# Moving the products of R's powers with the input matrix ahead, in a fused layer-norm and graph-ODE kernel

## The chip, the cores and the metric

One Trainium2 chip; the program runs on 8 cores (two dies of four), each on two of the sixteen batches, with no communication. The metric is device time in microseconds of the slowest core. TensorE (PE) multiplies, PE's weight loads are PEld, VectorE is DVE, ScalarE is ACT, GpSimd is POOL, and SyncE (SP) issues all transfers.

## The reference

```python
h = relu(layernorm(x))                      # x: 16 x 512 x 128
x0 = h
h = x0 @ fc_in_w.T + fc_in_b
alph = sigmoid(alpha_train)[:, None]
w_eff = w * clip(d, 0, 1) @ w.T
dt = 1 / 8
for _ in range(8):
    ax = adj @ h                            # adj: 512 x 512
    f = alph * 0.5 * (ax - h) + h @ w_eff - h + x0
    h = h + dt * f
out = x + h
```

## The kernel before

The Euler step is h <- L h + h R + dt x0, with L = dt/2 diag(alph) adj plus a diagonal, and R = dt w_eff. Because L acts on the nodes and R on the features, eight steps are a polynomial in L and R, and the kernel evaluates it by four giant steps with L squared. What it needs are:

- R's powers 1 to 8 (`R`, 128 x 9 x 128), made by three doublings: `powers_of_r` on TensorE (L360), copied out by VectorE (L543, the first two) and ScalarE (L297, L304).
- L and its transpose, and L2T, the transpose of L squared (`L2T`), summed in four PSUM banks (`ps_acc`) block by block. Every fp32 operand of these products is split into a high part in the fp32r format and a low part (`_hi` by ScalarE, `_lo` by VectorE, L536), and each product is made of three of them. `transpose_l(k)` (L384) makes column k of the transpose; `l2_high_part` (L392) and `l2_low_parts` (L397, L400) add block k for k = 0, 1, 2; `l2_last` (L349 to L351) adds the last block once the others are in.
- C, the coefficients of x0: sums of binomial factors times R's powers, plus binomial factors times FR, the products of the input matrix fc with R's powers (`add_c` L651, `add_fr` for FR). FR was made by `fr(0)` and `fr(1)` (L370), 512 columns each, for powers 1 to 4 and 5 to 8.
- G, products of the bias with R's powers (`make_g` L442), which ScalarE copies out of PSUM with binomial factors (`g_whole` L291).
- The layer norm: VectorE's statistics (L574), ten small GpSimd operations and ScalarE's `std` (L312) between them, VectorE's reciprocal (L707), a Newton step on GpSimd (L209 to L215), and the normalisation: batch 0 by VectorE (L580), batch 1 by ScalarE. TensorE transposes the result (`transpose_x0`, L413).
- After that the first S (x0 times fc transposed), Z = L x0, q (C's terms), and four giant steps of L2T, all on TensorE with splits between.

The order is written by hand, engine by engine, and engines meet by semaphores; each engine executes strictly in its order. Warm-up matmuls (`warm_up`, L355) of bf16 zeros fill TensorE's time: `WARM_UP` = 22 at the start, and `FILL_R` behind each step of R's powers. SyncE issues all loads in one queue: `columns`, adj's first column, its first row, the second shell, `matrices` (fc and fc transposed), the remaining shells, x for both batches, and the bias rows. `columns` holds alpha, d, the bias column and w transposed; R and the gate wait for it.

Of the kernel before, what the change touches and what calls it, by code (L numbers as in the profile page):

```python
# [33 lines left out]
P = 128  # L34
# [3 lines left out]
GIANT = STEPS // 2  # L38

WARM_UP = 22  # L40
FILL_R = (4, 4, 4)


def shell_blocks(t_count):
# [1 line left out]
    return [[(r, s) for r in range(s, t_count)] + [(s, c) for c in range(s + 1, t_count)] for s in range(t_count)]  # L46


def build(nc, x0_rows, x1_rows, adj_column0, adj_row0, adj_shell1, adj_shell2, adj_shell3, columns, matrices, fc_b, out):
    x_rows, adj_shells = [x0_rows, x1_rows], [None, adj_shell1, adj_shell2, adj_shell3]  # L50
    T, D = x0_rows.shape[1:]
    NB = len(x_rows)
    N = T * P
    assert D == P and N == 512 and NB == 2 and columns.shape[1] == T + 2 + P
    shells = shell_blocks(T)
    shell_start = [sum(len(b) for b in shells[:s]) for s in range(T)]

    with ExitStack() as ctx:
        def sb(name, shape, dt=F32):
            return ctx.enter_context(nc.sbuf_tensor(name, shape, dt))  # L60
# [7 lines left out]
        def sem(name):  # L68
            return ctx.enter_context(nc.semaphore(name))
# [1 line left out]

        xs = sb("xs", [P, NB, T, D])
        adj_sb = sb("adj_sb", [P, T * T, P])
        cols = sb("cols", [P, T + 2 + P])
        mats = sb("mats", [P, 2, P])
        b_rows = sb("b_rows", [P, P])
        alpha_sb, d_col, b_col, wT = cols[:, 0:T], cols[:, T:T + 1], cols[:, T + 1:T + 2], cols[:, T + 2:T + 2 + P]
        fc_sb, fcT = mats[:, 0, :], mats[:, 1, :]


        ident, dt_ident = sb("ident", [P, P]), sb("dt_ident", [P, P])
# [14 lines left out]
        R = sb("R", [P, STEPS + 1, P])  # L96
# [17 lines left out]
        x0T = sb("x0T", [P, NB, N])  # L114
# [8 lines left out]
        ps_acc = banks("ps_acc", T)  # L123
# [3 lines left out]
        ps_fr = [ps_tp[0], ps_tp[1]]  # L127
        ps_x0T = [ps_st[0], ps_st[1]]
        ps_q = ps_step[1]
        ps_g = [ps_tp[0], ps_acc[1]]  # L130
        ps_z = [ps_st[0], ps_acc[0]]


        cols_in, mats_in, b_in, row_in = sem("cols_in"), sem("mats_in"), sem("b_in"), sem("row_in")
        shell_in, x_in = [sem(f"shell_in{s}") for s in range(T)], [sem(f"x_in{b}") for b in range(NB)]

        ones_set, warm_set, zeros_set, ident_set, dt_ident_set = (
# [25 lines left out]
        @block.sync  # L163
        def _(sp):
            sp.dma_start(cols[:], columns).then_inc(cols_in, 16)
            sp.dma_start(adj_sb[:, 0:T, :], adj_column0).then_inc(shell_in[0], 16)
            sp.dma_start(adj_sb[:, T:2 * T - 1, :], adj_row0).then_inc(row_in, 16)
            for s in range(1, T):
                lo, hi = shell_start[s], shell_start[s] + len(shells[s])
                sp.dma_start(adj_sb[:, lo:hi, :], adj_shells[s]).then_inc(shell_in[s], 16)  # L170
                if s == 1:
                    sp.dma_start(mats[:], matrices).then_inc(mats_in, 16)
            for b in range(NB):
                sp.dma_start(xs[:, b], x_rows[b]).then_inc(x_in[b], 16)
            sp.dma_start(b_rows[:], fc_b.partition_broadcast(P)).then_inc(b_in, 16)
            for t in range(T):
                sp.wait_ge(y_set, t + 1)
                sp.dma_start(out[:, t], y[:, t]).then_inc(stored, 16)
            sp.wait_ge(stored, 16 * T)
# [167 lines left out]
        def _(pe):  # L347
# [5 lines left out]
            def warm_up(count):  # L353
                for _ in range(count):
                    nc.tensor.matmul(ps_acc[T - 1][:, 0:P], warm[:], warm[:], start=True, stop=True)  # L355

            def powers_of_r(n, by, lo, hi):

                pe.wait_ge(R_set, n)
                nc.tensor.matmul(ps_tp[1][:, 0:(hi + 1 - lo) * P], R[:, by, :], R[:, lo:hi + 1, :],  # L360
                                 start=True, stop=True).then_inc(R_done, 1)

            def fr(n):

                if n:
                    pe.wait_ge(R_set, 4)
                else:
                    pe.wait_ge(mats_in, 16)
                    pe.wait_ge(G_set, 1)
                nc.tensor.matmul(ps_fr[n][:], fc_sb, R[:, 1 + 4 * n:5 + 4 * n, :], start=True, stop=True).then_inc(FR_done, 1)  # L370

            def transpose_l(k):

                pe.wait_ge(L_dve_set, k + 1)
                if k < T - 1:
                    pe.wait_ge(L_col_set, k + 1)
                if k:
                    pe.wait_ge(L_row0_set, 1)
                if k > 1:
                    pe.wait_ge(L_row_set, k - 1)  # L380
                if k >= 2:
                    pe.wait_ge(LT_lo_set, k - 1)
                for r in range(T):
                    ins = nc.tensor.transpose(ps_st[k % 2][:, r * P:(r + 1) * P], L[:, r, k, :], ident[:])  # L384
                ins.then_inc(LT_done, 1)
# [8 lines left out]
            def l2_low_parts(k):  # L394
                pe.wait_ge(LT_lo_set, k + 1)
                for m in range(T):
                    nc.tensor.matmul(ps_acc[m][:], L_hi[:, k, m, :], LT_lo[:, k, :], start=False, stop=False)  # L397
                pe.wait_ge(L_lo_set, k + 1)
                for m in range(T):
                    nc.tensor.matmul(ps_acc[m][:], L_lo[:, k, m, :], LT_hi[:, k, :], start=False, stop=False)  # L400
# [25 lines left out]

            def first_s(b):

                pe.wait_ge(mats_in, 16)
                pe.wait_ge(x0T_set, b + 1)  # L430
                pe.wait_ge(FR_used, b + 1)
                for t in range(T):
                    ins = nc.tensor.matmul(ps_tp[b][:, t * D:(t + 1) * D], x0T[:, b, t * P:(t + 1) * P], fcT, start=True, stop=True)  # L433
                ins.then_inc(S4_done, 1)

            def make_g(n):

                if n:
                    pe.wait_ge(R_set, 4)
                    pe.wait_ge(L2T_lo_set, 2)  # L440
                pe.wait_ge(b_square_set, 1)
                nc.tensor.matmul(ps_g[n][:], b_square[:], R[:, 1 + 4 * n:5 + 4 * n, :], start=True, stop=True).then_inc(G_done, 1)  # L442
# [49 lines left out]
            nc.tensor.matmul(ps_tp[1][:, 0:P], wTd[:], wT, start=True, stop=True).then_inc(R_done, 1)  # L492
            warm_up(FILL_R[0])
            powers_of_r(1, 1, 1, 1)
            warm_up(FILL_R[1])
            powers_of_r(2, 2, 1, 2)
            warm_up(FILL_R[2])
            pe.wait_ge(ident_set, 1)
            transpose_l(0)
            powers_of_r(3, 4, 1, 4)  # L500
            make_g(0)
            l2_high_part(0)
            transpose_l(1)
            l2_low_parts(0)
            transpose_l(2)
            l2_high_part(1)
            l2_low_parts(1)
            transpose_l(3)
            l2_high_part(2)
            l2_low_parts(2)  # L510
            fr(0)
            fr(1)
            transpose_x0(0)
            l2_last(0)
            transpose_x0(1)
# [18 lines left out]
        def _(dve):  # L534
# [32 lines left out]
            def lt_low(k):  # L567
                dve.wait_ge(LT_hi_set, k + 1)
                lo_part(LT_lo[:, k, :], ps_st[k % 2][:], LT_hi[:, k, :]).then_inc(LT_lo_set, 1)

            def statistics(b):
                dve.wait_ge(x_in[b], 16)
                for t in range(T):
                    ins = nc.vector.bn_stats(stats[:, b * T + t, :], xs[:, b, t, :])  # L574
                return ins
# [58 lines left out]
            def r_terms(k, most):  # L634

                return [(k, R[:, j, :], DT * comb(k + j, k)) for j in range(1, min(most, STEPS - 1 - k) + 1)]

            def in_turn(*lists):
                return [term for n in range(max(map(len, lists))) for terms in lists for term in terms[n:n + 1]]
# [4 lines left out]
            def add_c(terms):  # L644

                for k, matrix, factor in terms:
                    if k in last_of_k:
                        dve.wait_ge(C_chain, last_of_k[k])
                    c_k = C[:, k % 2, GIANT - 1 - k // 2, :]
                    so_far = c_k if k in last_of_k else dt_ident[:]  # L650
                    nc.vector.scalar_tensor_tensor(c_k, matrix, factor, so_far, ALU.mult, ALU.add).then_inc(C_chain, 1)  # L651
                    added[0] += 1
                    last_of_k[k] = added[0]
# [37 lines left out]
            lt_low(0)  # L691
            make_l(1)
            l_low(0)
            dve.wait_ge(dt_ident_set, 1)
            dve.wait_ge(R_set, 2)
            add_c(in_turn(r_terms(0, 2), r_terms(1, 1)))
            make_l(2)
            statistics(0)
            lt_low(1)
            l_low(1)  # L700
            make_l(3)
            statistics(1).then_inc(ln_chain, 1)
            add_c(r_terms(3, 4))
            lt_low(2)
            l_low(2)
            dve.wait_ge(std_set, 1)
            nc.vector.reciprocal(rstd0[:], std[:]).then_inc(ln_chain, 1)  # L707
            lt_low(3)
            l_low(3)
            dve.wait_ge(ln_chain, 11)  # L710
            normalize(0)
            add_fr(0)
            add_fr(1)
            x0T_low(0)
            x0T_low(1)
# [85 lines left out]
```

## Time and profile before

| | us |
|---|---|
| Times of two runs (median 72.61) | 71.85, 73.37 |
| Profiled execution, its own time | 71.85 |
| Its span (slowest core, 0) | 70.1 |
| Spans of the eight cores | 69.5 to 70.1 |
| PE busy | 65.5 (93%) |
| DVE busy | 50.0 (71%) |
| ACT busy | 27.9 (40%) |
| POOL busy | 8.8 (12%) |

The busy share says that TensorE is nearly always at work, but it is an average over filler, products that bound the time, and products that wait; where the time is decided is read from the waits and from the timeline of each engine. The span counts from the first to the last instruction of a core; the rest of the time lies around it.

### The profile page before, as it was taken

Reading aid. Unit: us, or ns where it says so; the run is one execution under the profiler, and the core shown is the slowest. Engines: PE = TensorE matmul, PEld = TensorE weight load, DVE = VectorE, ACT = ScalarE, POOL = GpSimd, SP = SyncE. Lnnn points to the kernel's source line nnn. Section 1 sums busy time; section 2 is a strip of 40 time slices with the busy share of each in tenths; the row PEclk is TensorE's granted clock in tenths of the full one; section 3 lists DMA queues with packets and bytes.
Section 4 is the critical chain, followed back from the end, with each engine's and each line's share of the span. In section 5 each row is a group of like instructions: output and inputs, shape, how many; then the busy total and the mean of one; then the engine's idle time right before and its main releaser. Section 6 shows DMA issues by size and latency. Waiting matters only on the chain.

```text
span 70.1 us, 1129 instructions; the slowest of 8 cores (69.5 to 70.1 us)
## 1 busy us (share of the span) xinstructions
PE 65.5 (93%) x402; PEld 56.1 (80%) x402; DVE 50.0 (71%) x137; ACT 27.9 (40%) x68; POOL 8.8 (12%) x27
## 2 busy tenths in 40 slices
PE   4999999999959999999999999999999999999940
PEld 4986487888618898778999878787899999999930
DVE  1435799994399699999999998589772850880440
ACT  5754579934935990692162002022020620440000
POOL 5180000085300000000000004124040000000000
PEclk9999999999999999999999999999999999999999
DMA  0969960000000000000000000000000000000062
GB/s 1 168 79 272 304 195 32 5 9 0 0 5 0 0 0 0 0 0 0 0 0 0 9 0 0 0 0 0 0 0 0 0 9 0 0 0 0 0 206 94
DMA packets 2021, 2.43 MB, mean 35 GB/s; under 512 B 224, under 2 KB 1504, under 8 KB 2016
## 3 DMA queue, kind: packets, MB, share of 16 engines
q1 hardware_dynamic: 2016, 2.36, 13.1%
q8 instruction: 3, 0.05, 0.3%
q14 instruction: 2, 0.02, 0.1%
HBM read 1.84 MB, written 0.52 MB: 34 GB/s over the span
## 4 chain that ended last, share of the span: by engine, by line
PE 66%; DVE 12%; DMA 8%; POOL 3%; ACT 3%; issue 2%; SPq 1%; DVEq 0%
PE ps_acc L351 11%; PE ps_acc L349 11%; PE ps_acc L350 11%; DMA adj_sb<-adj_row 8%; PE ps_tp L351 5%; PE ps_tp L350 5%; PE ps_tp L349 5%; PE ps_st L351 4%; PE ps_st L350 4%; PE ps_st L349 4%; DVE L_lo L536 3%; PE ps_tp L433 3%; DVE stats L574 2%; DVE LT_lo L536 2%; ACT centered L314 2%
## 5 line engine op out<-in xcount | busy, mean ns | idle before, releaser
L285 ACT ACTIVATE S_hi<-S 128x256 fp32r<-128x256 f32 x12 | 5.0, 418 | 20.4 <-DVE S L627 20.4
L351 PE MATMUL ps_acc<-S_hi,L2T_lo 128*128 128x256 f32 x32 | 9.1, 283 | 0.0
L349 PE MATMUL ps_acc<-S_hi,L2T_hi 128*128 128x256 f32 x32 | 9.0, 282 | 0.0
L350 PE MATMUL ps_acc<-S_lo,L2T_hi 128*128 128x256 f32 x32 | 9.0, 280 | 0.0
L536 DVE TENSOR_TENSOR S_lo<-S,S_hi 128x256 fp32r<-128x256 f32 (+1 forms) x14 | 7.0, 506 | 0.3 <-ACT S_hi L285 0.3
L219 POOL TENSOR_TENSOR xq<-q,xs 128x256 f32<-128x256 f32 x4 | 2.9, 735 | 30.3 <-DVE q L617 30.3
L651 DVE SCALAR_TENSOR_TENSOR C<-R,C 128x128 f32<-128x128 f32 x25 | 6.1, 286 | 0.3
L350 PEld LDWEIGHTS ps_acc<-S_lo,L2T_hi 128*128 128x128 f32 x32 | 6.1, 190 | 0.0
L349 PEld LDWEIGHTS ps_acc<-S_hi,L2T_hi 128*128 128x128 f32 x32 | 6.0, 188 | 0.0
L351 PEld LDWEIGHTS ps_acc<-S_hi,L2T_lo 128*128 128x128 f32 x32 | 6.0, 187 | 0.0
L355 PE MATMUL ps_acc<-warm 128*128 128x128 bf16 x34 | 4.1, 297 | 1.0 <-DVE warm L669 1.0
L355 PEld LDWEIGHTS ps_acc<-warm 128*128 128x128 bf16 x34 | 3.6, 142 | 1.3 <-DVE warm L669 1.0
L351 PE MATMUL ps_tp<-S_hi,L2T_lo 128*128 128x256 f32 x16 | 4.5, 283 | 0.0
L627 DVE TENSOR_TENSOR S<-ps_acc,q 128x256 f32<-128x256 f32 x6 | 2.6, 426 | 2.8 <-PE ps_acc L351 2.6
L351 PE MATMUL ps_st<-S_hi,L2T_lo 128*128 128x256 f32 x16 | 4.5, 283 | 0.0
L349 PE MATMUL ps_st<-S_hi,L2T_hi 128*128 128x256 f32 x16 | 4.5, 282 | 0.0
L349 PE MATMUL ps_tp<-S_hi,L2T_hi 128*128 128x256 f32 x16 | 4.5, 282 | 0.0
L350 PE MATMUL ps_st<-S_lo,L2T_hi 128*128 128x256 f32 x16 | 4.5, 280 | 0.0
L350 PE MATMUL ps_tp<-S_lo,L2T_hi 128*128 128x256 f32 x16 | 4.5, 280 | 0.0
L536 DVE TENSOR_TENSOR LT_lo<-ps_st,LT_hi 128x512 fp32r<-128x512 f32 x4 | 2.7, 686 | 1.5 <-ACT LT_hi L256 1.4
L617 DVE TENSOR_TENSOR q<-ps_acc,B 128x512 f32<-128x512 f32 x4 | 2.8, 688 | 1.3 <-PE ps_acc L351 1.3
L392 PE MATMUL ps_acc<-LT_hi,L_hi 128*128 128x512 f32 x12 | 3.5, 415 | 0.0
(151 smaller groups left out, 166.1 us busy)
## 6 DMA issues: line engine op xcount, KB each, us to landing
xs<-x_rows SPq DMA_DIRECT2D x2, 256.0 KB, 6.8
out<-y SPq DMA_DIRECT2D x4, 128.0 KB, 1.8
adj_sb<-adj_shell SPq DMA_DIRECT2D x1, 320.0 KB, 6.1
adj_sb<-adj_column SPq DMA_DIRECT2D x1, 256.0 KB, 4.5
adj_sb<-adj_row SPq DMA_DIRECT2D x1, 192.0 KB, 5.7
adj_sb<-adj_shell SPq DMA_DIRECT2D x1, 192.0 KB, 6.4
mats<-matrices SPq DMA_DIRECT2D x1, 128.0 KB, 5.9
cols<-columns SPq DMA_DIRECT2D x1, 67.0 KB, 1.9
```

The source lines that it names most:

```text
L219: nc.gpsimd.tensor_tensor(xq[:, t], q[:, t, :, GIANT - 1, :], xs[:, :, t, :], ALU.add).then_inc(xq_set, 1)
L285: nc.scalar.activation(S_hi[(s + 1) % 2][:, t], S[:, t], ACT.Copy).then_inc(S_hi_set, 1)
L349: nc.tensor.matmul(o, a[0], b[0], start=start, stop=False)
L350: nc.tensor.matmul(o, a[0], b[1], start=False, stop=False)
L351: return nc.tensor.matmul(o, a[1], b[0], start=False, stop=stop)
L355: nc.tensor.matmul(ps_acc[T - 1][:, 0:P], warm[:], warm[:], start=True, stop=True)
L392: nc.tensor.matmul(ps_acc[m][:], L_hi[:, k, m, :], LT_hi[:, k, :], start=(k == 0), stop=False)
L433: ins = nc.tensor.matmul(ps_tp[b][:, t * D:(t + 1) * D], x0T[:, b, t * P:(t + 1) * P], fcT, start=True, stop=True)
L536: return nc.vector.tensor_tensor(lo, full, hi.bitcast(F32), ALU.subtract)
L617: nc.vector.tensor_tensor(q[:, t, b].rearrange("p j d -> p (j d)"), ps_q[n % 4][:], B[:, t], ALU.add).then_inc(q_set, 1)
L627: nc.vector.tensor_tensor(S[:, t], step_rows(s, t), q[:, t, :, s, :], ALU.add).then_inc(S_set, 1)
L651: nc.vector.scalar_tensor_tensor(c_k, matrix, factor, so_far, ALU.mult, ALU.add).then_inc(C_chain, 1)
```

## The change

fc moves into `columns` (128 columns more per row), and the tensor behind the second shell holds only fc transposed. FR of the powers 1 to 4 is made in three pieces (`early_fr`): powers 1 and 2 each behind the next power's product, powers 3 and 4 together behind the last. The fillers go from 4, 4, 4 to 5, 1, 6. G's first half, which shared that place and a PSUM bank with FR, moves behind the second block of L squared, into the other bank. On VectorE, the statistics of batch 1 stand right behind those of batch 0; the C terms of R's powers stand later; FR's first C terms and the normalisation stand ahead of the last two splits of L.

```diff
-FILL_R = (4, 4, 4)
+FILL_R = (5, 1, 6)
...
-        mats = sb("mats", [P, 2, P])
+        cols = sb("cols", [P, T + 2 + 2 * P])
+        fcT = sb("fcT", [P, P])
...
-        ps_g = [ps_tp[0], ps_acc[1]]
+        ps_g = [ps_tp[1], ps_acc[1]]
...
+            def high_fr():
+
+                pe.wait_ge(G_set, 1)
+                nc.tensor.matmul(ps_fr[1][:], fc_sb, R[:, 5:9, :], start=True, stop=True).then_inc(FR_done, 1)
+
+            def early_fr(lo, hi):
+
+                pe.wait_ge(cols_in, 16)
+                pe.wait_ge(R_set, min(hi, 3))
+                ins = nc.tensor.matmul(ps_fr[0][:, (lo - 1) * P:hi * P], fc_sb, R[:, lo:hi + 1, :], start=True, stop=True)
+                if hi == 4:
+                    ins.then_inc(FR_done, 1)
...
             powers_of_r(1, 1, 1, 1)
+            early_fr(1, 1)
             warm_up(FILL_R[1])
             powers_of_r(2, 2, 1, 2)
+            early_fr(2, 2)
             warm_up(FILL_R[2])
             pe.wait_ge(ident_set, 1)
             transpose_l(0)
             powers_of_r(3, 4, 1, 4)
-            make_g(0)
+            early_fr(3, 4)
             l2_high_part(0)
             transpose_l(1)
             l2_low_parts(0)
             transpose_l(2)
             l2_high_part(1)
             l2_low_parts(1)
+            make_g(0)
             transpose_l(3)
             l2_high_part(2)
             l2_low_parts(2)
-            fr(0)
-            fr(1)
+            high_fr()
```

TensorE between the first product (wTd, `L492`) and the first product of L squared, before and then as changed; `ps_tp` takes R's powers, G and FR, `warm` is a filler:

```order
L492 MATMUL ps_tp<-cols,wTd 128x128
L355 MATMUL ps_acc<-warm 128x128 x4
L360 MATMUL ps_tp<-R 128x128
L355 MATMUL ps_acc<-warm 128x128 x4
L360 MATMUL ps_tp<-R 128x256
L355 MATMUL ps_acc<-warm 128x128 x4
L384 MATMUL ps_st<-ident,L 128x128 x4
L360 MATMUL ps_tp<-R 128x512
L442 MATMUL ps_tp<-R,b_square 128x512
```

```order
L496 MATMUL ps_tp<-cols,wTd 128x128
L355 MATMUL ps_acc<-warm 128x128 x5
L360 MATMUL ps_tp<-R 128x128
L372 MATMUL ps_tp<-R,cols 128x128
L355 MATMUL ps_acc<-warm 128x128
L360 MATMUL ps_tp<-R 128x256
L372 MATMUL ps_tp<-R,cols 128x128
L355 MATMUL ps_acc<-warm 128x128 x6
L388 MATMUL ps_st<-ident,L 128x128 x4
L360 MATMUL ps_tp<-R 128x512
L372 MATMUL ps_tp<-R,cols 128x256
```

The G product of 512 columns left this place for one behind the second block, ahead of the last transposes of L; three pieces of FR (L372) came, and the number of fillers in the three groups is 12 as before.

VectorE from L_lo of block 0 to the C terms of FR, before and then as changed (`ps_st1` and `ps_st0` tell LT_lo of blocks 1, 2 and 3 apart, in this order):

```order
L651 SCALAR_TENSOR_TENSOR C<-R,C 128x128
L551 SCALAR_TENSOR_TENSOR L<-adj_sb,gate,diag_blocks 128x128
L574 BN_STATS stats<-xs 128x6 x4
L536 TENSOR_TENSOR LT_lo<-ps_st1,LT_hi 128x512
L536 TENSOR_TENSOR L_lo<-L,L_hi 128x512
L551 SCALAR_TENSOR_TENSOR L<-adj_sb,gate,diag_blocks 128x128
L574 BN_STATS stats<-xs 128x6 x4
L651 SCALAR_TENSOR_TENSOR C<-R,dt_ident 128x128
L651 SCALAR_TENSOR_TENSOR C<-R,C 128x128 x3
L536 TENSOR_TENSOR LT_lo<-ps_st0,LT_hi 128x512
```

```order
L557 SCALAR_TENSOR_TENSOR L<-adj_sb,gate,diag_blocks 128x128
L580 BN_STATS stats<-xs 128x6 x8
L542 TENSOR_TENSOR LT_lo<-ps_st1,LT_hi 128x512
L542 TENSOR_TENSOR L_lo<-L,L_hi 128x512
L557 SCALAR_TENSOR_TENSOR L<-adj_sb,gate,diag_blocks 128x128
L657 SCALAR_TENSOR_TENSOR C<-R,dt_ident 128x128 x2
L657 SCALAR_TENSOR_TENSOR C<-R,C 128x128
L542 TENSOR_TENSOR LT_lo<-ps_st0,LT_hi 128x512
L542 TENSOR_TENSOR L_lo<-L,L_hi 128x512
L712 RECIPROCAL rstd0<-std 128x8
L657 SCALAR_TENSOR_TENSOR C<-ps_tp0,dt_ident 128x128 x4
L586 TENSOR_SCALAR normed<-xs,mean,rstd 128x128 x4
```

All eight statistics now stand together, ahead of the splits of block 1; the normalisation and the C terms of FR (`ps_tp0`) stand right behind the reciprocal, where LT_lo and L_lo of block 3 stood. ScalarE's order is the same as before: G's copies, `std`, LT_hi of block 3.

## Rows read from the trace of the kernel before

**Rows 1.** Spans of the cores: core, span, mean granted TensorE clock.
```profile
core 0: 70.1 us, clock 1.000
...
core 6: 69.9 us, clock 1.000
```

**Rows 2.** Timeline of PE, core 0 (start us, us, operation, idle before and releaser).
```profile
15.23 0.60 PE L384 MATMUL ps_st<-ident,L 128*128 128x128 f32 x4
...
21.05 0.66 PE L413 MATMUL ps_st<-ident,normed 128*128 128x128 f32 x4 [0.75 <-DVE normed L580]
21.46 0.48 PE L349 MATMUL ps_acc<-LT_hi,L_hi 128*128 128x512 f32 x1
```

**Rows 3.** Timeline of PE, core 6.
```profile
4.50 0.80 PE L360 MATMUL ps_tp<-R 128*128 128x128 f32 x2
5.08 0.63 PE L355 MATMUL ps_acc<-warm 128*128 128x128 bf16 x4
5.67 1.22 PE L360 MATMUL ps_tp<-R 128*128 128x256 f32 x2
6.69 0.43 PE L355 MATMUL ps_acc<-warm 128*128 128x128 bf16 x4
6.95 0.61 PE L384 MATMUL ps_st<-ident,L 128*128 128x128 f32 x4
...
15.60 0.60 PE L384 MATMUL ps_st<-ident,L 128*128 128x128 f32 x4
...
18.81 1.88 PE L370 MATMUL ps_tp<-R,mats 128*128 128x512 f32 x4
20.98 0.66 PE L413 MATMUL ps_st<-ident,normed 128*128 128x128 f32 x4 [0.29 <-DVE normed L580]
21.39 0.48 PE L349 MATMUL ps_acc<-LT_hi,L_hi 128*128 128x512 f32 x1
```

**Rows 4.** One tile's instructions, core 0: FR's passes (ns min/median/max, starts).
```profile
L370 PE MATMUL ps_tp<-R,mats x4: 590/592/592, 18.4 to 19.7; 128*128 128x512 f32 x4
```

**Rows 5.** Timeline of PE, core 2.
```profile
5.32 0.70 PE L360 MATMUL ps_tp<-R 128*128 128x256 f32 x2 [0.16 <-DVE R L543]
...
20.74 0.66 PE L413 MATMUL ps_st<-ident,normed 128*128 128x128 f32 x4 [0.90 <-DVE normed L580]
```

**Rows 6.** Timeline of ACT, core 0.
```profile
13.91 0.76 ACT L291 ACTIVATE G<-ps_tp 128x128 f32<-128x128 f32 x4
16.79 0.21 ACT L312 ACTIVATE std<-var_eps 128x8 f32<-128x8 f32 x1 [2.11 <-POOL var_eps L207]
```

**Rows 7.** Timeline of POOL, core 0.
```profile
15.35 0.23 POOL L202 TENSOR_SCALAR apart_sq<-apart_sq 128x8 f32<-128x8 f32 x1
...
15.87 0.60 POOL L205 TENSOR_TENSOR apart_sq<-apart_sq,halves 128x8 f32<-128x8 f32 x1
...
18.17 0.20 POOL L215 TENSOR_TENSOR rstd<-newton,rstd 128x8 f32<-128x8 f32 x1
```

**Rows 8.** Timeline of DVE, core 0.
```profile
13.16 0.87 DVE L574 BATCH_NORM_STATS2 stats<-xs 128x6 f32<-128x128 f32 x4
...
15.72 0.68 DVE L536 TENSOR_TENSOR L_lo<-L,L_hi 128x512 fp32r<-128x512 f32 x1
17.03 0.20 DVE L707 RECIPROCAL rstd<-std 128x8 f32<-128x8 f32 x1 [0.63 <-ACT std L312]
...
19.89 1.11 DVE L580 TENSOR_SCALAR normed<-xs,mean,rstd 128x128 f32<-128x128 f32 x4
20.91 0.88 DVE L651 SCALAR_TENSOR_TENSOR C<-ps_tp,dt_ident 128x128 f32<-128x128 f32 x4
```

**Rows 9.** DMA issues (size, us to landing); GB/s in 40 slices of 1.5 to 4 us, core 0.
```profile
xs<-x_rows SPq DMA_DIRECT2D x2, 256.0 KB, 6.8
...
cols<-columns SPq DMA_DIRECT2D x1, 67.0 KB, 1.9
...
GB/s 0 0 0 17 69 43 120 257 274 206 77 133 98 0 66 0 98 98 98 98 197 262 295 262 426 360 295 254 221 189 90 107 98 74 98 98 98 98 74 90
```

More of the change, by code:

```diff
@@ L40, with build @@
 WARM_UP = 22
-FILL_R = (4, 4, 4)
+FILL_R = (5, 1, 6)
 def shell_blocks(t_count):
     return [[(r, s) for r in range(s, t_count)] + [(s, c) for c in range(s + 1, t_count)] for s in range(t_count)]
-def build(nc, x0_rows, x1_rows, adj_column0, adj_row0, adj_shell1, adj_shell2, adj_shell3, columns, matrices, fc_b, out):
+def build(nc, x0_rows, x1_rows, adj_column0, adj_row0, adj_shell1, adj_shell2, adj_shell3, columns, fc_wT, fc_b, out):
     x_rows, adj_shells = [x0_rows, x1_rows], [None, adj_shell1, adj_shell2, adj_shell3]
@@ L53, in build @@
     N = T * P
-    assert D == P and N == 512 and NB == 2 and columns.shape[1] == T + 2 + P
+    assert D == P and N == 512 and NB == 2 and columns.shape[1] == T + 2 + 2 * P
     shells = shell_blocks(T)
@@ L73, in build @@
         adj_sb = sb("adj_sb", [P, T * T, P])
-        cols = sb("cols", [P, T + 2 + P])
-        mats = sb("mats", [P, 2, P])
+        cols = sb("cols", [P, T + 2 + 2 * P])
+        fcT = sb("fcT", [P, P])
         b_rows = sb("b_rows", [P, P])
         alpha_sb, d_col, b_col, wT = cols[:, 0:T], cols[:, T:T + 1], cols[:, T + 1:T + 2], cols[:, T + 2:T + 2 + P]
-        fc_sb, fcT = mats[:, 0, :], mats[:, 1, :]
+        fc_sb = cols[:, T + 2 + P:T + 2 + 2 * P]
         ident, dt_ident = sb("ident", [P, P]), sb("dt_ident", [P, P])
@@ L129, in build @@
         ps_q = ps_step[1]
-        ps_g = [ps_tp[0], ps_acc[1]]
+        ps_g = [ps_tp[1], ps_acc[1]]
         ps_z = [ps_st[0], ps_acc[0]]
-        cols_in, mats_in, b_in, row_in = sem("cols_in"), sem("mats_in"), sem("b_in"), sem("row_in")
+        cols_in, fcT_in, b_in, row_in = sem("cols_in"), sem("fcT_in"), sem("b_in"), sem("row_in")
         shell_in, x_in = [sem(f"shell_in{s}") for s in range(T)], [sem(f"x_in{b}") for b in range(NB)]
@@ L171, in _ @@
                 if s == 1:
-                    sp.dma_start(mats[:], matrices).then_inc(mats_in, 16)
+                    sp.dma_start(fcT[:], fc_wT).then_inc(fcT_in, 16)
             for b in range(NB):
@@ L361, in powers_of_r @@
                                  start=True, stop=True).then_inc(R_done, 1)
[L363 to L370, printed above, removed]
+            def high_fr():
[7 more added lines that the diff above has]
+                    ins.then_inc(FR_done, 1)
             def transpose_l(k):
@@ L427, in first_s @@
             def first_s(b):
-                pe.wait_ge(mats_in, 16)
+                pe.wait_ge(fcT_in, 16)
                 pe.wait_ge(x0T_set, b + 1)
@@ L432, in first_s @@
                 for t in range(T):
-                    ins = nc.tensor.matmul(ps_tp[b][:, t * D:(t + 1) * D], x0T[:, b, t * P:(t + 1) * P], fcT, start=True, stop=True)
+                    ins = nc.tensor.matmul(ps_tp[b][:, t * D:(t + 1) * D], x0T[:, b, t * P:(t + 1) * P], fcT[:], start=True, stop=True)
                 ins.then_inc(S4_done, 1)
             def make_g(n):
+                pe.wait_ge(R_set, 4)
                 if n:
-                    pe.wait_ge(R_set, 4)
                     pe.wait_ge(L2T_lo_set, 2)
@@ L693, in _ @@
             l_low(0)
-            dve.wait_ge(dt_ident_set, 1)
-            dve.wait_ge(R_set, 2)
-            add_c(in_turn(r_terms(0, 2), r_terms(1, 1)))
             make_l(2)
             statistics(0)
+            statistics(1).then_inc(ln_chain, 1)
             lt_low(1)
@@ L701, in _ @@
             make_l(3)
-            statistics(1).then_inc(ln_chain, 1)
-            add_c(r_terms(3, 4))
+            dve.wait_ge(dt_ident_set, 1)
+            dve.wait_ge(R_set, 3)
+            add_c(in_turn(r_terms(0, 2), r_terms(1, 1)))
             lt_low(2)
@@ L707, in _ @@
             nc.vector.reciprocal(rstd0[:], std[:]).then_inc(ln_chain, 1)
+            add_fr(0)
+            dve.wait_ge(ln_chain, 11)
+            normalize(0)
             lt_low(3)
             l_low(3)
-            dve.wait_ge(ln_chain, 11)
-            normalize(0)
-            add_fr(0)
+            add_c(r_terms(3, 4))
             add_fr(1)
@@ L781 @@
         **{f"adj_shell{s}": np.ascontiguousarray(shells[s]) for s in range(1, T)},
-        "columns": np.ascontiguousarray(np.concatenate([alpha.reshape(T, P).T, d[:, None], fc_b[:, None], w.T], axis=1)),
+        "columns": np.ascontiguousarray(np.concatenate([alpha.reshape(T, P).T, d[:, None], fc_b[:, None], w.T, fc_w], axis=1)),
         "fc_b": np.ascontiguousarray(fc_b),
-        "matrices": np.ascontiguousarray(np.stack([fc_w, fc_w.T], axis=1)),
+        "fc_wT": np.ascontiguousarray(fc_w.T),
     }
```

## Prediction

> **What bounds the kernel now.** I read four views in this order. First the spans of the cores: eight nearly equal programs, 70.1 us on core 0 and 69.9 us on core 6 [rows 1]; the kernel's time is that of the slowest. Then TensorE's timeline on core 0: it waits once after its warm-up, 0.75 us ahead of the first transpose of the layer-normed input, until VectorE has written `normed`; the transposes begin at 21.05 us and the first last-part product of L squared at 21.46 [rows 2]. From there to the end TensorE has no idle row at all, so the span is that start plus a fixed tail: 70.1 - 21.46 = 48.6 us on core 0, 69.9 - 21.39 = 48.5 us on core 6 [rows 1 to 3]. Whatever the change does must show in when that product starts. Third, the same place on other cores. Core 6 waits only 0.29 us [rows 3], core 2 0.90 us [rows 5]. On core 6 TensorE itself is late: ready at 20.98 - 0.29 = 20.69, on core 2 at 20.74 - 0.90 = 19.84. The early rows say why. On core 6 a fp32 product of 128x128 takes 5.08 - 4.50 = 0.58 us and the 128x256 one still 6.69 - 5.67 = 1.02 us [rows 3], while core 2's 128x256 is over in 0.70 us with its tail [rows 5]: twice 256 columns in 1.02 us is half the rate of twice 512 in 0.86 later on [rows 4], so TensorE runs its first microseconds at the lower of its two levels, 1.2 of 2.4 GHz, though the granted clock stands at 1.000 for the whole span [rows 1], and core 6 leaves that level later. So core 0 has 0.75 us to win and core 6, whose span is only 0.2 us shorter, just 0.29. Fourth, the chain that ends the wait: VectorE's last statistics (end 13.16 + 0.87 = 14.03), a chain of small GpSimd operations, ScalarE's `std` at 16.79, VectorE's reciprocal at 17.03, GpSimd's Newton step, done at 18.17 + 0.20 = 18.37, then VectorE's LT_lo and L_lo, and `normed` at 19.89 [rows 6 to 8].
>
> **The bigger first transfer.** `columns` grows from 67 KB by 64 KB (65.5 thousand bytes), still 128 rows, each longer; the 128 KB tensor behind it shrinks by as much, so what follows the second shell comes as before. The landing took 1.9 us [rows 9]. The highest rate in a slice of that stretch is 426 GB/s, which makes the extra bytes 0.15 us; the 67 KB between 1.75 and 2.25 us moved at 134 GB/s, which makes them 0.49 us [rows 9]. As no row is added and each only gets longer, I take 0.15. The product of wTd waits for it, so TensorE's whole early part, the first column and the first row of adj come 0.15 us later.
>
> **TensorE ahead of the moved G product.** A fp32 pass of 512 columns takes (19.7 - 18.4)/3 = 0.43 us and a product has two [rows 4]: 0.86 us for 512 columns, 0.43 for 256, 0.21 for 128 at the higher level. In front of where G will stand, the change removes 0.86 us (G's first half, from behind the last powers), adds 0.43 (the 256-column piece) and 0.21 (the piece of R2, warm), and adds two fillers at (6.95 - 6.69)/4, about 0.065 us, the 6.95 being 6.69 plus four starts of a row that ends at 7.12: 0.13. That is -0.09 us. The piece of R1 stands in place of three of four fillers, while the next product waits for VectorE's copy of R2: between 5.08 and 5.67 us on core 6, 0.59 us [rows 3]. By columns at the lower level the piece takes 0.43 and, with the one filler left (0.11 at that level), is hidden; by the product of its own shape it takes 0.58 and sticks out by 0.10. I take the second, the nearest row: +0.10. The fifth filler ahead is hidden in the same way under R1's copy. On core 6 the moved G therefore starts where the last transposes of L start now, 15.60 [rows 3], at 15.60 - 0.09 + 0.10 + 0.15 = 15.76.
>
> **What stands between G and the product that counts.** This is the heart of the forecast. The diff brings the second statistics forward by two splits, one L block and three C terms; with 0.60 a split and about 0.2 a term that would be some 2 us, from 13.16 to 11.2, and as xs lands 6.8 us after its issue [rows 9], which SyncE reaches a good 4 us into the span, it cannot be much sooner than that; GpSimd is done nearly 2 us sooner. But ScalarE executes in order, and its order is unchanged: G's four copies stand ahead of `std`. Today they run at 13.91, long before `var_eps` [rows 6]; with G's product moved two stages back, `std` waits for TensorE instead. From the start of G's product: 1.02 us to the end of its second pass (0.86 and 0.16, as a pass lasts 0.59 and the next starts after 0.43 [rows 4]) and 0.04 to ScalarE, 0.68 for the four copies (0.76, of which the next operation overlaps some 0.08, as VectorE's C terms start at 20.91 against a row that ends at 21.00), 0.21 for `std`, 0.05 to VectorE; from reciprocal to the end of the Newton step 18.37 - 17.03 = 1.34; 0.05 of signalling; four normalisations 20.91 - 19.89 = 1.02; LT_lo 0.60 (L_lo's shape, less the overlap), L_lo 0.68, and 0.07 to TensorE [rows 6 to 8]: 5.76 us. The hops of 0.04 to 0.07 are estimates, from 16.79 + 0.21 = 17.00 against 17.03. FR's four C terms, 0.88 us, run beside the Newton step and cost nothing. TensorE's own work in that time: G 0.86, the transposes and passes of L's third block 18.81 - 15.60 = 3.21, one product of FR instead of two 0.86, and the x transposes 21.46 - 21.05 = 0.41 [rows 2, 3]: 5.34 us. So the wait moves from in front of the x transposes to behind them and is 5.76 - 5.34 = 0.42 us long, now for L_lo of the last block.
>
> **The sum.** Core 6: 15.76 + 5.76 = 21.52 against 21.39, span 70.0. Core 0: 15.23 - 0.09 + 0.10 + 0.15 + 5.76 = 21.15 against 21.46, span 69.8. The slowest is 70.0 us instead of 70.1. The profiled execution took 71.85 us, 1.75 more than its span [rows 1], so **71.8 us**. The two timings shown are 71.85 and 73.37, their median 72.61; the sum is made against the execution whose profile I have.
>
> Edits at no cost, and their cover. Today two groups of four C terms of FR follow from 20.91; as changed, four R terms and one group of FR's follow L_lo, whose end on core 0 is 21.15 - 0.07 = 21.08. So VectorE reaches the x0T splits at most 0.17 us later than now; what covers it are TensorE's own transposes and last-part products, which stand between. LT_lo and L_lo of block 1 come later by four statistics (0.87) less three terms (0.6); TensorE's product with LT_hi of that block covers these 0.3 us, and without the cover they would be paid ahead of G. The split into pieces needs no more weight loading than the sum has, since a load lies beside the pass before it.
>
> **Rivals.**
>
> *The wait vanishes.* If ScalarE's copies or the hops are quicker than I put them, the 0.42 us goes, and core 6 ends at 69.6: 71.4 us. With R1's piece at its low bound (-0.10), 71.3. For it: a sum of ten terms leaves room; against it: each but the hops comes from a row. Chance 0.15.
>
> *The clock rises later: slower.* The early part is no longer the same stream: a pause of 0.15 to 0.49 us ahead of the first product, and fp32 pieces in place of bf16 fillers. All cores differ already by 20.69 - 19.84 = 0.85 us in when TensorE is ready [rows 3, 5]. If the slowest core leaves the lower level later by another such amount, TensorE is the bound and the time is 71.8 + 0.85 = 72.7 us. It decides from a delay of some 1.7 us of the rise (half of that is lost), and would pass 2% from 3 us on. Against it: core 2 paused 0.16 us ahead of its 128x256 product and ran it at the higher level [rows 5]. Chance 0.13. The Trainium skill, TensorE: Matmul & The Clock Gate (Part 1: The HAM clock gate), says that the slow level is the default and that activity lifts it; by it a pause could postpone the rise, and the early rows agree that the rise differs from core to core, without telling how near a pause of this length comes.
>
> *The Newton step is held up.* Beside a VectorE operation with two SBUF inputs (L_lo from L and L_hi, from 15.72), one GpSimd operation took 0.60 us, where the one at 15.35, beside the LT_lo that stands ahead of it and reads PSUM, took 0.23 [rows 7, 8]. Now the four Newton operations run beside FR's four C terms, 0.88 us in all. If the chain lost these whole 0.88 us: 72.7 us. Against it: these terms read PSUM for one input, as LT_lo does. Chance 0.04. The Trainium skill, SBUF - State Buffer (Who interferes with whom), has VectorE and GpSimd share one pair of ports, held for an instruction's length, and wants two SBUF inputs on VectorE's side; by that rule this rival is out, and the two rows agree.
>
> *The bigger transfer costs its upper bound.* 0.34 us more: 72.1 us. Chance 0.08.
>
> **How the numbers follow.** Forecast 0.60, and the four rivals 0.40 together. The range reaches from the first rival with a run's scatter of about 0.3 us below it, 71.0, to the clock rival, 72.7. A difference of 2% (1.4 us) is about what a measurement of this kernel can tell from no change. Faster by more would need 70.4 us, below every case here: 0.03. Slower by more, above 73.3, is reached only by a clock rise 3 us late, or by two of the slower rivals at once: 0.06. Within: 0.91.
>
> **What would show it.** In the changed profile: no idle row ahead of the x transposes, and one of 0.2 to 0.6 us ahead of the first last-part product, released by L_lo; `std` released by ScalarE's own G copies, not by GpSimd, within 0.2 us of 17; the first product of wTd later by about 0.15; VectorE reaching x0T_lo at about 22.9. I am wrong if `std` runs near 15, if a second wait appears after 21 us, or if early 128x256 products take 1 us on every core.

## The result, and the profile after

The changed kernel is slower: ratio 1.023 to the kernel before, interval 1.0157 to 1.0302, so whether the loss is more than 2% stays open. Its median is 73.86 us over 13 executions (72.80 to 80.29) against 73.24 over 12 (71.71 to 73.62). The ratio compares executions within 1.5% of each kernel's fastest alone, and that is why it is larger than the quotient of the medians, 1.008: most executions of the kernel before also have one to three cores that end late, as shown below.

The forecast was 71.8 us with a range of 71.0 to 72.7 and no change. It was wrong.

First the spans of the profiled execution, which took 73.88 us, core by core:

```profile
core 0: 69.2 us, clock 1.000
core 1: 69.8 us, clock 1.000
core 2: 71.3 us, clock 1.000
core 3: 72.1 us, clock 0.999
core 4: 71.4 us, clock 0.995
core 5: 69.2 us, clock 1.000
core 6: 71.9 us, clock 0.998
core 7: 71.7 us, clock 0.995
```

These are two groups, not one value with scatter. Cores 0, 1 and 5 ended at 69.2 to 69.8, where before they ended at 69.8 to 70.1; core 0 gained 0.9 us, core 1 nothing. The other five ended at 71.3 to 72.1, where before they ended at 69.5 to 69.9. The time is that of the slowest. So the change does gain on some cores, and loses 1.5 to 2.5 us on the others.

Who waited for whom on TensorE of core 3, the slowest (us in total, times, longest us):

```profile
PE ps_acc L355 <- DVE warm L675: 1.0, 1, 1.0
PE ps_tp L496 <- DVE wTd L681: 0.8, 1, 0.8
PE ps_acc L349 <- DVE L_lo L542: 0.3, 1, 0.3
```

The wait ahead of the transposes of the normalised input [rows 2] is gone, and 0.3 us ahead of the first last-part product stands in its place, as forecast. The second row belongs to the term that the forecast had put at 0.15 us: TensorE waits 0.8 us for wTd, which waits for `columns`. On this core `columns` lands 3.1 us after its issue; before, it took 2.3 on the same core, and 1.9 on core 0 [rows 9]. Before and after, core 3:

```profile
cols<-columns SPq DMA_DIRECT2D x1, 67.0 KB, 2.3
```
```profile
cols<-columns SPq DMA_DIRECT2D x1, 131.0 KB, 3.1
```

Over the eight cores the semaphore of `columns` is full at 2.82 to 4.02 us into the span; before, at 2.63 to 3.14.

Timeline of TensorE in the early part, core 3 (slow) and core 1 (quick) of the same execution:

```profile
4.37 0.80 PE L496 MATMUL ps_tp<-cols,wTd 128*128 128x128 f32 x2 [0.84 <-DVE wTd L681]
...
6.73 1.22 PE L360 MATMUL ps_tp<-R 128*128 128x256 f32 x2
...
9.67 1.42 PE L360 MATMUL ps_tp<-R 128*128 128x512 f32 x2
10.93 0.59 PE L372 MATMUL ps_tp<-R,cols 128*128 128x256 f32 x2
11.17 1.05 PE L396 MATMUL ps_acc<-LT_hi,L_hi 128*128 128x512 f32 x3
```

```profile
3.38 0.80 PE L496 MATMUL ps_tp<-cols,wTd 128*128 128x128 f32 x2
...
5.73 1.17 PE L360 MATMUL ps_tp<-R 128*128 128x256 f32 x2
6.74 0.39 PE L372 MATMUL ps_tp<-R,cols 128*128 128x128 f32 x2
...
7.74 1.02 PE L360 MATMUL ps_tp<-R 128*128 128x512 f32 x2
8.60 0.59 PE L372 MATMUL ps_tp<-R,cols 128*128 128x256 f32 x2
8.85 1.28 PE L396 MATMUL ps_acc<-LT_hi,L_hi 128*128 128x512 f32 x4
```

Subtract row by row. The product of wTd is 4.37 - 3.38 = 0.99 us later on core 3, that of R2 with R's powers still 1.00 us. Then the distance grows: 9.67 - 7.74 = 1.93 at the 512-column product and 11.17 - 8.85 = 2.32 at L squared, and the spans differ by 72.1 - 69.8 = 2.3. The 512-column product takes 10.93 - 9.67 = 1.26 us on core 3 and 0.86 on core 1. TensorE of core 3 is still at the lower of its two levels, 1.2 of 2.4 GHz, until some way into that product, that of core 1 until about 6.7 us, the end of its 128x256 product (6.74 - 5.73 = 1.01 us); the granted clock of both stands near 1. Of the 2.3 us, then, 1.0 are the late transfer and 1.3 the late clock. Early 128x256 products of about 1 us stand on six of the eight cores; the prediction had named them, on every core, as a sign of being wrong.

What stands behind G, on core 3, ScalarE and GpSimd:

```profile
18.85 0.79 ACT L291 ACTIVATE G<-ps_tp 128x128 f32<-128x128 f32 x4 [2.35 <-PE ps_tp L446]
19.50 0.23 ACT L312 ACTIVATE std<-var_eps 128x8 f32<-128x8 f32 x1
```
```profile
17.61 0.20 POOL L207 TENSOR_SCALAR var_eps<-apart_sq 128x8 f32<-128x8 f32 x1
```

GpSimd had `var_eps` at 17.61 + 0.20 = 17.81, and `std` starts at 19.50 right behind G's copies, which waited 2.35 us for TensorE. Before, `std` waited for `var_eps` [rows 6].

### The profile page after: what moved, and what is told of

The parts are those of the page before. It is cut to its first block, busy times and chain, and to the rows that moved or that the text cites. A ratio compares the mean times of both kernels' runs of the same rounds, so it can differ in the third digit from the quotient of the medians.

```text
span 72.1 us, 1140 instructions; the slowest of 8 cores (69.2 to 72.1 us)
## 1 busy us (share of the span) xinstructions
PE 67.4 (93%) x406; PEld 58.3 (81%) x406; DVE 49.8 (69%) x137; ACT 27.7 (38%) x68; POOL 9.6 (13%) x27
## 4 chain that ended last, share of the span: by engine, by line
PE 84%; DVE 5%; DMA 4%; ACT 1%; POOL 1%; issue 1%
PE ps_acc L349 11%; PE ps_acc L351 11%; PE ps_acc L350 10%; PE ps_tp L351 5%; PE ps_tp L350 5%; PE ps_tp L349 5%; DMA cols<-columns 4%; PE ps_tp L360 4%; PE ps_st L351 4%; PE ps_st L350 4%; PE ps_st L349 4%; PE ps_acc L396 3%; PE ps_acc L401 3%; PE ps_acc L404 3%; PE ps_tp L437 2%; PE ps_st L388 2%
## 5 line engine op out<-in xcount | busy, mean ns | idle before, releaser
L360 PE MATMUL ps_tp<-R 128*128 128x128 f32 (+2 forms) x6 | 3.4, 670 | 0.0
```

## The experiments

Theory A: `columns` lands later than the added bytes explain, TensorE pauses ahead of its first product, and on cores with that pause it reaches the higher level later, which costs more than the pause. Theory B: the loss comes from the new order, R's pieces among R's powers, G late, the new wait.

The table gives the executions of each kernel and, from the span of every core in each of them, how many cores ended above 70.9 us (late cores, below); the one execution of 80.29 us is left out.

| kernel | median us | executions | cores above 70.9 |
|---|---|---|---|
| before (in these comparisons) | 73.03 | 38 | 43 of 304 |
| changed | 73.84 | 12 | 43 of 96 |
| e1, transfer alone | 73.69 | 4 | 25 of 32 |
| e2, fc by a transfer of its own | 71.79 | 4 | 0 of 32 |
| e3, changed, 32 fillers | 72.23 | 10 | 1 of 80 |
| e4, before, 13 fillers | 73.15 | 10 | 34 of 80 |
| e5, e2 and G earlier | 72.06 | 4 | 2 of 32 |
| e6, fc by ScalarE's queue | 73.69 | 4 | 13 of 32 |
| e7, first column after columns | 73.21 | 1 | 1 of 8 |
| e8, before, 28 fillers | 72.13 | 10 | 1 of 80 |
| e9, e5, 26 fillers | 71.51 | 4 | 0 of 32 |
| e10, e5, 24 fillers | 71.56 | 4 | 0 of 32 |

### e1: the transfer alone, in the kernel before

```diff
-        cols = sb("cols", [P, T + 2 + P])
-        mats = sb("mats", [P, 2, P])
+        cols = sb("cols", [P, T + 2 + 2 * P])
+        fcT_sb = sb("fcT", [P, P])
...
-                    sp.dma_start(mats[:], matrices).then_inc(mats_in, 16)
+                    sp.dma_start(fcT_sb[:], fc_wT).then_inc(mats_in, 16)
```

> The kernel before with one part of the change alone: the input matrix rides in the columns tensor (131 KB instead of 67) and the tensor behind the second shell shrinks; every engine's order and the fillers 22, 4, 4, 4 stay. Theory A (the columns tensor lands later and TensorE, idle until then, also reaches its higher clock level later): columns seen by VectorE at 2.9 to 4.0 us instead of 2.65 to 3.16, TensorE idle 0.1 to 1 us ahead of the wTd product on most cores, and on some of them the 128x512 product of R's powers 3 and 4 starts after 9 us instead of 7.4 or less; spans of those cores 71 to 73 us, time 73.5 to 75 us. Theory B (the transfer is cheap and the loss comes from the new order: G's late product, R's pieces, the wait ahead of the last-part product): the time is that of the kernel before within 1%.

Measured: 73.69 us median, ratio 1.0138 (1.0045 to 1.0232), spans of 71.2 to 72.0 on all cores. `columns` landed at 3.01 to 3.98 us. Core 0, TensorE:

```profile
4.54 0.80 PE L492 MATMUL ps_tp<-cols,wTd 128*128 128x128 f32 x2 [1.00 <-DVE wTd L675]
...
9.19 1.63 PE L360 MATMUL ps_tp<-R 128*128 128x512 f32 x2
10.66 1.02 PE L442 MATMUL ps_tp<-R,b_square 128*128 128x512 f32 x2
```

It is the picture of the changed kernel's core 3, the pause and then the slow 512-column product (10.66 - 9.19 = 1.47 us), with no other part of the change present. Only one core passed 9 us at that product, fewer than I wrote. The time alone would not decide between A and B, as the interval begins at 1.0045; the spans do, since all eight are over the 70.1 us of before. The transfer by itself is enough for a loss of this size. Two cores do not fit so neatly: cores 6 and 7 show no idle row ahead of the first product, which starts at 3.56 and 3.65 us, and still reach the higher level late: their 512-column products take 1.49 and 1.67 us.

### e2: the change without the bigger transfer

```diff
             sp.dma_start(cols[:], columns).then_inc(cols_in, 16)
+            sp.dma_start(fc_own[:], fc_w).then_inc(fc_in, 16)
...
-                pe.wait_ge(cols_in, 16)
+                pe.wait_ge(fc_in, 16)
                 pe.wait_ge(R_set, min(hi, 3))
```

> The changed kernel, but columns keeps its 67 KB and the input matrix comes by a transfer of its own, second in the queue; order of all engines as changed, the pieces of FR wait for that transfer. Theory A: columns lands as in the kernel before, at 2.6 to 3.2 us, the idle time ahead of the wTd product goes back to under 0.2 us, the slowest core's span is 69.5 to 70.5 where no core reaches its higher clock late, and the time is 71.2 to 72.3 us, below the kernel before by up to 1%; the first column of adj is issued 0.45 us later, which may cost some of it. Theory B: the loss stays, 73.5 us or more, with spans over 71 us on cores that had columns by 3.2 us.

Measured: 71.79 us median (71.69 to 72.13), ratio 0.9888 (0.9776 to 0.9999), spans of 69.0 to 70.0 and no late core in four executions. `columns` lands at 2.64 to 2.91. Everything else of the change is in this kernel, so the new order is no loss, and B falls. What the order gains is less than the ratio says: in its ten executions of 38 without a late core the kernel before took 71.86 to 72.56 us, median 72.16, so the order is worth some 0.4 us, and the rest is that late cores are missing here. The first column, issued 0.45 us later, made TensorE wait 0.17 to 0.41 us on three cores.

### e3: the changed kernel with more fillers

```diff
-WARM_UP = 22
+WARM_UP = 32
```

> The changed kernel with 32 fillers at the start instead of 22, so that TensorE is busy until about 4.6 us whether columns has landed or not. Theory A with the clock part (a pause ahead of the first product makes TensorE reach the higher level later): no core is idle ahead of the wTd product, the product of R's powers 3 and 4 starts before 9 us on all cores, spans of all cores 69.8 to 71.0 us, time 71.8 to 72.8 us, so faster than the changed kernel by 1 to 2 us although each core's first product starts no earlier. Theory A without it (only the landing counts): the cores with a late landing stay at 71 to 72 us. Theory B: nothing but the delay of up to 1.2 us on cores that had columns early, so slower than the changed kernel.

Measured: 72.23 us median, 9 of 10 executions between 72.16 and 72.27, spans of 69.6 to 70.4. `columns` landed as late as 3.61 us, but TensorE was never idle. Core 1, with the same rows as above:

```profile
4.39 0.74 PE L496 MATMUL ps_tp<-cols,wTd 128*128 128x128 f32 x2
...
6.70 0.70 PE L360 MATMUL ps_tp<-R 128*128 128x256 f32 x2
...
8.23 1.02 PE L360 MATMUL ps_tp<-R 128*128 128x512 f32 x2
```

This is the cleanest proof of the clock part. The product of wTd starts at 4.39 us, as late as on core 3 of the changed kernel (4.37), yet the 512-column product starts at 8.23 instead of 9.67: 1.44 us are won by filling the pause with zeros. The price is in the cores that had `columns` early: no core of this execution is below 69.6. The tenth execution took 73.96 us, with one core at 72.2; why is not known.

### e4: the kernel before with a pause

```diff
-WARM_UP = 22
+WARM_UP = 13
```

> The kernel before with 13 fillers at the start instead of 22 and nothing else: its TensorE ends its fillers at about 2.6 us and pauses 0.6 to 1 us until the wTd product, which depends on columns alone and starts as before at 3.2 to 3.7. Theory A with the clock part: some cores reach the higher level some 3 us later and end at 71.5 us or more, time 73.3 to 74.5 us. Without it: no core's span changes by more than 0.2 us, time as the kernel before.

Measured: 73.15 us median, 72.92 to 73.89; ratio 1.0081 (1.0027 to 1.0136). Core 1, with `columns` at 2.76 us, first in the kernel before (where it came at 2.74) and then here:

```profile
3.33 0.77 PE L492 MATMUL ps_tp<-cols,wTd 128*128 128x128 f32 x2
...
7.05 1.02 PE L360 MATMUL ps_tp<-R 128*128 128x512 f32 x2
7.91 1.02 PE L442 MATMUL ps_tp<-R,b_square 128*128 128x512 f32 x2
```

```profile
3.31 0.79 PE L492 MATMUL ps_tp<-cols,wTd 128*128 128x128 f32 x2 [0.74 <-DVE wTd L675]
...
7.96 1.92 PE L360 MATMUL ps_tp<-R 128*128 128x512 f32 x2
9.67 1.16 PE L442 MATMUL ps_tp<-R,b_square 128*128 128x512 f32 x2
```

The first product is on time (3.31), and the 512-column one takes 1.71 us instead of 0.86: a pause alone, with nothing late, delays the higher level. But the size I had written was too large: the spans are 70.2 to 71.3 in this profile, none at 71.5. Core by core they are 0.3 to 1.6 us longer than in the profile of before, instead of a few losing 1.5. The time is that of the kernel before (73.04 in the same comparison), as the rival had it; the rival fell by the spans. On cores 2 to 4 `columns` itself came late, at 3.23 to 3.41 us, so core 1 is the clean case.

### e7: the first column issued after columns has landed

```diff
+            sp.wait_ge(cols_in, 16)
             sp.dma_start(adj_sb[:, 0:T, :], adj_column0).then_inc(shell_in[0], 16)
```

> The changed kernel, with SyncE issuing adj's first column only after columns (131 KB) has landed. Theory (columns' packets are all through by 2.8 us on every core, but the completion counts reach the semaphore late because the next transfer's packets are already being moved): columns lands at 2.6 to 3.0 us on all eight cores. Rival (131 KB simply takes until 3 to 4 us to complete): it still lands at 3 to 4 us on most cores. The rest of the kernel gets later by 1 to 1.5 us through the late first column, so its time is 73.5 to 75 us in both cases.

Measured, in one execution: `columns` lands at 2.72 to 2.92 us on all eight cores, at 131 KB. On core 2 it took 3.3 us from its issue in the changed kernel, and here 2.2:

```profile
cols<-columns SPq DMA_DIRECT2D x1, 131.0 KB, 3.3
```
```profile
cols<-columns SPq DMA_DIRECT2D x1, 131.0 KB, 2.2
```

So 131 KB do not take until 3 or 4 us. In the changed kernel's trace the last packet of `columns` ends at 2.49 to 2.82 us on the eight cores, some 0.2 us later than the 2.24 to 2.69 of before, much as the 0.15 us of the sum; but the semaphore's last count comes 0.3 to 1.4 us behind the last packet when the first column's packets follow at once, and here 0.3 us behind it on every core. What inside the transfer engines holds the counts back was not tried. The time, 73.21, is a little under what I wrote. Its one core above 70.9 us is late for another reason: TensorE waits 0.75 us at 14.96 us for VectorE's LT_lo.

### e6: fc by ScalarE's queue

Against e2:

```diff
-            sp.dma_start(fc_own[:], fc_w).then_inc(fc_in, 16)
...
+            act.dma_start(fc_own[:], fc_w).then_inc(fc_in, 16)
```

> As the kernel with the input matrix in a transfer of its own, but issued by ScalarE at its start instead of second in SyncE's queue, so that SyncE issues adj's first column 0.45 us earlier. If that issue is what makes TensorE wait 0.1 to 0.4 us for the first column's block there: these waits go and the time is 71.5 to 71.7. If the two queues' transfers get into each other's way: columns lands later than 3.2 us on some cores and the time is 72.5 or more.

Measured: 73.69 us median, ratio 1.0196 (1.011 to 1.0281); `columns`, 67 KB again, lands at 2.73 to 3.53 us, and four cores pause 0.32 to 0.55 us. Beside e2, the same bytes from the same place, this shows that the size of `columns` is not all that counts: so does what else is being moved while it completes. e4 agrees: there 67 KB, followed at once by the first column, landed as late as 3.41 us.

A pause does not always bring a late rise. Cores 5 and 6 here:

```profile
4.08 0.80 PE L499 MATMUL ps_tp<-cols,wTd 128*128 128x128 f32 x2 [0.55 <-DVE wTd L684]
...
6.44 1.22 PE L363 MATMUL ps_tp<-R 128*128 128x256 f32 x2
```

```profile
4.02 0.74 PE L499 MATMUL ps_tp<-cols,wTd 128*128 128x128 f32 x2 [0.48 <-DVE wTd L684]
...
6.01 0.70 PE L363 MATMUL ps_tp<-R 128*128 128x256 f32 x2
```

Nearly the same pause, yet core 6 has the higher level at 6.0 us, as core 7 has after 0.48 us, and these two end at 69.7 and 69.9; core 5 ends at 71.8. What decides on a given core is not shown.

### e5, e9, e10: G earlier, and a few more fillers

Against e2:

```diff
             transpose_l(1)
             l2_low_parts(0)
+            make_g(0)
             transpose_l(2)
...
             l2_low_parts(1)
-            make_g(0)
```

> The changed kernel with the input matrix in a transfer of its own (second in the queue) and G's first half one block earlier, behind the low parts of block 0. Theory on the wait of 0.28 us ahead of the last-part product (ScalarE's std is held by G's copies, which wait for G's product): std moves from about 17 us to when GpSimd delivers var_eps, 15 to 16 us, L_lo of the last block is ready before TensorE needs it, the idle row of 0.28 us ahead of the last-part product goes, and the time is 0.2 to 0.3 us below the same kernel with G in its late place, 71.5 us. Rival (the wait comes from the order on VectorE, with the normalisation ahead of L_lo, wherever std stands): the 0.28 us stays and the time is 71.8.

Measured: the wait ahead of the last-part product is gone on seven of eight cores (0.38 us on core 4). ScalarE of core 2:

```profile
15.06 0.76 ACT L294 ACTIVATE G<-ps_tp 128x128 f32<-128x128 f32 x4
16.58 0.21 ACT L315 ACTIVATE std<-var_eps 128x8 f32<-128x8 f32 x1 [0.76 <-POOL var_eps L210]
```

`std` waits for GpSimd again, not for G. Two executions took 71.23 and 71.30 us; two had one core above 70.9 each (72.83, 73.64), so the median of 72.06 says little. G's late place did hold `std`. With 26 and 24 fillers in place of 22:

> The kernel with the input matrix in a transfer of its own and G's first half one block earlier, with 26 fillers at the start instead of 22, so that the wTd product starts at 3.76 us on a core that has columns by 3.2. Theory (late cores come from a pause ahead of the wTd product, and four more fillers cover it; four fillers cost 0.43 us at the lower level, which the earlier rise gives back in part): no idle ahead of the wTd product on any core, no core above 70.5 us in nearly all executions, median 71.3 to 71.7 us, below the kernel before by 2% or a little more on its median of 73.1. Rival (late cores come by chance wherever the fillers end): still one or two executions in four above 72.5 us, median 72 us.

> The same with 24 fillers, so that the wTd product starts at 3.55 us at the earliest. Theory: between the kernels with 22 and 26 fillers: fewer executions with a late core than with 22 (two of four), best executions 71.2 to 71.4 us. Rival: the same share of late executions as with 22 fillers.

Measured: 71.51 (71.25 to 71.81), ratio 0.986 (0.9769 to 0.995), and 71.56 (71.24 to 71.94), ratio 0.9855 (0.9772 to 0.9937). No core was late in eight executions. Both beat the kernel before and the changed one; between 24 and 26 nothing can be told apart.

### e8: the kernel before with more fillers

```diff
-WARM_UP = 22
+WARM_UP = 28
```

> The kernel before with 28 fillers at the start instead of 22: TensorE is busy until about 4.0 us on every core and the wTd product starts 0.3 to 0.7 us later than now. Theory (the cores that end at 71.2 to 71.8 us in most executions of the kernel before are those that reach the higher clock level late, after a short pause): no core ends above 70.8 us in nearly all executions, median 71.9 to 72.3 us against 73.0 to 73.2. Rival (these cores are late for another reason, such as a late first row of adj): the same share of executions keeps a core above 71 us, and the median is that of the kernel before or 0.3 to 0.5 us more.

Measured: 72.13 us median, 71.87 to 72.31 in nine of ten executions, where the kernel before has 73.07 in the same comparison. The ratio is 0.9952 (0.9907 to 0.9998). One core of 80 still ended late, at 71.8 us. So more fillers take away the late cores of the kernel before, as they do those of the changed kernel. The arithmetic fits: 22 fillers end at 3.3 us, the product starts 0.55 us after the landing, and a core whose `columns` comes after about 2.8 pauses; e4, with the same transfers, has three landings at 3.23 to 3.41. That the cause is the same is not read from a trace, as the one trace of that kernel has no late core; in it cores 3 and 4, with `columns` at 3.06 and 3.14 us, paused at most 0.2 us and rose in time.

## Why the prediction was wrong

**The bigger first transfer** is the step that failed. The sum took 0.15 us and bounded it by 0.49 us, both from how fast bytes moved [rows 9]. The bytes did come 0.2 us later. But the product waits for the landing, and that came 0.2 us later on the best core and 0.9 us on the worst (2.82 against 2.63, 4.02 against 3.14). The trace of before had the hint: on core 0 packets through by 2.24 us and a landing at 2.66, on core 4 2.31 and 3.14. The rival that gave this transfer its upper bound was too small for the same reason, 0.34 us.

**The clock rival** described what happened, with too small a chance (0.13) and too small a size. It priced a rise 1.7 us late at 0.85 us, and set against it that core 2 paused 0.16 us [rows 5]. That row was no evidence for pauses of 0.4 to 1.0 us. On four cores the higher level came some 3 us later than on core 1 (9.3 to 10.5 us against 6.7, an estimate from the lengths of the products), which cost 1.3 us on core 3; the rival's rate, half of the delay, was about right. The two failures are one chain, and I had given them separate chances: the late transfer makes the pause, and the pause makes a late clock likely, though not certain (e6). The Trainium skill, TensorE: Matmul & The Clock Gate (Part 1: The HAM clock gate), has the slow level as the default and activity lift it; by it a filled pause brings an earlier rise, and e3 against the changed kernel (8.23 against 9.67 us) agrees.

**One profile of eight good cores.** The execution that I read was one of the minority in which no core was late; over 38 later ones the kernel before had late cores in 28. Its median of 72.61 from 71.85 and 73.37 was, by these times, the mean of the two kinds, and the forecast went by the first alone.

**What held, and what did not.** `std` moved behind G's copies, though not to within 0.2 us of 17: it starts at 16.59 us on core 0 and 19.50 on core 3. The wait moved behind the x transposes and measured 0.28 us for 0.42; from the start of G's product to the first last-part product it took 20.69 - 14.89 = 5.80 us on core 0 for 5.76. No second wait appeared after 21 us. R1's piece is hidden, 5.57 - 5.14 = 0.43 us on core 1, the lower of its bounds, where I had taken 0.58 and +0.10. The Newton step was not held up: on core 3 its four operations took 0.20 to 0.21 us, the first of them beside FR's terms, as before [rows 7]. The Trainium skill, SBUF — State Buffer (Who interferes with whom), says that a VectorE instruction with at most one SBUF input, outside the modes that use both ports, does not get in GpSimd's way; the trace agrees. The gain was too low in the sum: on core 0 G's product starts at 14.89 us, where the sum has 15.23 - 0.09 + 0.10 + 0.15 = 15.39. Some of that is luck, as this core had its higher level earlier than before: from the product of wTd to the 128x256 product it took 2.05 us instead of 2.30. And e2's 71.79 us is the time that was forecast, but not the sum that was forecast: it has no bigger transfer, and its first column comes later.

## What to carry to other kernels

A transfer that the first product waits for is priced by its landing, not by its bytes: look at its completion on every core, and at what is queued right behind it. Where TensorE starts at its lower level, a pause of under a microsecond ahead of the first product can cost more later than it lasts (0.84 us, and 1.3 us more, on core 3); the filler should reach past the latest landing, not the usual one. And the time of eight cores is a maximum: a share of late cores of 14% already shows in most executions, so read the spans of all cores over several executions before trusting one profile.

## What the runs showed that I had not expected

- The last completion count of a 131 KB transfer came up to 1.4 us behind its last packet when 256 KB followed at once, and 0.3 us behind on all eight cores when nothing did (landing 2.82 to 4.02 us against 2.72 to 2.92).
- A granted clock of 1.000 says nothing of the lower level: core 2 of the changed kernel has 1.000 and 71.3 us. The level is read from the products, 1.26 against 0.86 us for the same one.
- Ten added matmuls of zeros made the changed kernel 1.6 us quicker (73.84 to 72.23), though on most cores they delayed the first product.
